# Attention step of a vision tower laid out anew: v products three heads late, two banks for the sums of o

## The chip, the cores and the metric

The kernel runs on one core of one Trainium2 chip. The metric is the device time of one execution in microseconds (us). Before the change the median of three runs is 1473.96 us (1473.09 to 1474.56).

## The reference, cut to what matters

Sixteen images are cut into 245 tokens of 192 features. They pass two transformer layers with a local mask, then a causal attention layer with LoRA weights, then a quantised feed-forward block. The change touches only the three attention layers. Each computes, for 12 heads of 16 features:

```python
xn = _ln(h, ln1_w[l], ln1_b[l])
qkv = (xn @ qkv_w[l].T).reshape(B, N, 3, H, hd)
attn = jnp.einsum('bhnd,bhmd->bhnm', q, k) * (scale * temp[l])
attn = jnp.where(mask[None, None], attn, -1000000000.0)
attn = jax.nn.softmax(attn, axis=-1)
o = jnp.einsum('bhnm,bhmd->bhnd', attn, v).transpose(0, 2, 1, 3).reshape(B, N, Dd)
h = h + o @ proj_w[l].T + proj_b[l]
```

## The kernel before, in words

**Numbers.** Every matmul operand is split into a high and a low half-precision part, so one product is three matmuls (`parts`, L1002). The high part is cast by ScalarE (ACT), the low part is a subtraction on VectorE (DVE), or on GpSimd (POOL) for the probabilities.

**A step.** An attention layer is a software pipeline of steps n = -1 to 16 (`attention_steps`, L142). Step n works on four images at once: n+3 is normalised, n+2 (`ahead`) gets its q and k, n+1 (`next_one`) gets its row maxima and its v, n (`current`) gets its probabilities and sums, and n-1 (`done`) is normalised, turned and projected. Each engine has its own hand-written order of a step; semaphores join them. The text calls image n+2's q and k product "the qk of n+2", and so on.

**The 12 slots of PE** (`step`, L1200). Slot hd issues `prob_product(n, hd)` (L1145: scores with keys on the partitions, two matmuls of 176 columns, in the causal layer a mask matmul and two more) and `max_product(n+1, hd)` (L1118: the same scores turned round, for the row maxima). Both write two banks in turn, so PE can be two heads ahead of ACT (the exponentials, L603, two per head) and of DVE (the maxima, L825, one reduction per head, two in the causal layer). Between the slots lie `attend(n, hd)` (L1163: 12 matmuls of 17 columns, 9 in the causal layer, into the bank `attended`, one column of which sums the probabilities), which waits for POOL's subtraction of that head (`split_probs`, L477); `qk` (L1090: 6 + 12 matmuls); `values` (L1110: 12); `project` (L1193: 12); `x_turn` (L1075) and `o_turn` (L1187), four transposes each; and `max_turn` (L1134). Before the change `attend(n, hd)` stands behind slot hd+2, so two slots behind its own product. `x_turn` and `o_turn` share the bank `turn`; `max_turn` writes into `work[1]`, which `qk` and `values` also use.

**The way of the maxima.** The maxima of 8 and then of 4 heads (g = 0 and 1) are scaled by DVE (`set_max`, L835), turned by PE (`max_turn`), copied by DVE (`max_row`, L842) and sent by the DMA queue of SyncE (SP) into a row of qT (`row_of_maxima`, L414). `prob_product(n, 0)` waits for the row of g = 0, `prob_product(n, 8)` for that of g = 1.

**The queue of SP** (L421). In each step, in this order: six transfers `spread(n+1, 1)`, the row of maxima (n, 1), two transfers `save(n+2)` which write q and k to DRAM, six transfers `spread(n+2, 0)` which read them back head by head, and the row of maxima (n+1, 0). SP waits in order, so whatever stands behind a waiting entry waits too:

```python
if within(n + 1): spread(l, n + 1, 1 - b, 1)
if within(n): row_of_maxima(l, n, b, 1)
if within(n + 2):
    save(l, n + 2, b)
    spread(l, n + 2, b, 0)
if within(n + 1): row_of_maxima(l, n + 1, 1 - b, 0)
```

`save` waits for both casts and both subtractions of that image's q and k (L396), `spread` for the landed save and for the products that still read the target (L405).

Of the kernel before, what the change touches and what calls it, by code (L numbers as in the profile page):

```python
# [41 lines left out]
C = 96  # L42
# [15 lines left out]
PB = 4  # L58
# [106 lines left out]
def tower(nc, ctx, keep, a, h, ident32):  # L165
# [72 lines left out]
    hid_banks = [[max_scores[0], max_scores[1], work[1]], [prob_scores[0], prob_scores[1], attended]]  # L238
# [94 lines left out]
    def raw_count(i):  # L333

        return sum(16 * (2 if preps[j][2] in ("proj", "fc1", "lora_in", "lora_out") else 1)
                   for j in range(i % 3, i + 1, 3))

# [101 lines left out]
    def _(pool):  # L439
# [36 lines left out]
        def attention(l, following):  # L476
# [11 lines left out]
            def step(n, b):  # L488
# [15 lines left out]
        def mlp(l, following):  # L504
# [6 lines left out]
            def run():  # L511
# [5 lines left out]
                following["norm"](0)  # L517
                split_hidden(IMAGES - 1, 1)
                following["norm"](1)
# [10 lines left out]
    def _(act):  # L530
# [34 lines left out]
        def turned_halves(t):  # L565

            return (turn[0:C, :].rearrange("p (c n) -> p c n", c=2), t[0:C, :, 0, :])

        def norm_apply(stage, n, b):
# [3 lines left out]
            for t in range(2):  # L573
                act.activation(xn[b][:, t * D:(t + 1) * D], h[:, n, t * D:(t + 1) * D], ACT.Identity,  # L574
                               bias=shift[b][:, t:t + 1], scale=rstd[b][:, t:t + 1]).then_inc(xn_ready, 1)

        def x_high(stage, n, b):
            act.wait_ge(x_turned, count(norms[stage], 1, n, 1))
            place, hi = turned_halves(xT[b])
            act.activation(hi, place, ACT.Copy).then_inc(xT_hi, 1)  # L580

        def attention(l, following):
            def o_high(n):
                act.wait_ge(o_turned, count(l, 1, n, 1))
                place, hi = turned_halves(oT)
# [30 lines left out]
            def step(n, b):  # L616
                far, ahead, next_one, done = n + 3, n + 2, n + 1, n - 1
                has_ahead, has_next, has_current, has_done = (within(m) for m in (ahead, next_one, n, done))
                if has_ahead:
                    x_high(att_stage[l], ahead, b)  # L620
                elif following and ahead < IMAGES + 2:
                    x_high(att_stage[l] + 1, ahead - IMAGES, b)
                if has_current:
                    exponentials(n, 0)
                    exponentials(n, 1)
                if has_ahead:
                    qk_high(ahead, b, 0)
                if has_current:
                    exponentials(n, 2)
                if has_ahead:  # L630
                    qk_high(ahead, b, 1)
                if has_current:
                    exponentials(n, 3)
                    exponentials(n, 4)
                if has_next:
                    values(next_one, 1 - b)
                if has_current:
                    exponentials(n, 5)
                if has_done:
                    o_high(done)  # L640
                if has_current:
                    exponentials(n, 6)
                if within(far):
                    norm_apply(att_stage[l], far, 1 - b)
                elif following and far < IMAGES + 2:
                    norm_apply(att_stage[l] + 1, far - IMAGES, 1 - b)
                if has_current:
                    for hd in range(7, HEADS):
                        exponentials(n, hd)
# [6 lines left out]
            return dict(norm=lambda m: norm_apply(att_stage[l], m, m), start=start,  # L656
                        run=lambda: attention_steps(act, -1, step))

        def mlp(l, following):
# [7 lines left out]
            def run():  # L667
                gelu(0, 0)
                with act.Fori(0, (IMAGES - 2) // 2) as i:
                    for u in range(2):  # L670
                        gelu(i * 2 + u + 1, 1 - u)
                        norm_apply(mlp_stage[l], i * 2 + u + 2, u)
                        x_high(mlp_stage[l], i * 2 + u + 2, u)
                following["norm"](0)
                gelu(IMAGES - 1, 1)
                following["start"]()
                following["norm"](1)
# [3 lines left out]
        def start(first):  # L681
            first["norm"](0)
            first["start"]()
            first["norm"](1)
# [5 lines left out]
    def _(dve):  # L690
# [98 lines left out]
        def x_out(stage, n, b):  # L789
# [3 lines left out]
            dve.tensor_tensor(xT[b][0:C, :, 1, :], turn[0:C, :].rearrange("p (c n) -> p c n", c=2), xT[b][0:C, :, 0, :],  # L793
                              ALU.subtract).then_inc(xT_ready, 1)

        def attention(l, following):
            stage = att_stage[l]

            def o_out(n):
                dve.wait_ge(oT_hi, count(l, 1, n, 1))  # L800
                dve.tensor_tensor(oT[0:C, :, 1, :], turn[0:C, :].rearrange("p (c n) -> p c n", c=2), oT[0:C, :, 0, :],
# [40 lines left out]
            def max_row(m, b, g):  # L842
# [3 lines left out]
                dve.tensor_copy(offset_row[g][:, :], work[1].bitcast(F16)[0:n, 0:P]).then_inc(max_out, 1)  # L846

            def normalise(n, b):
                sums = attended[:, 0:2 * HEADS * (HD + 1)].rearrange("p (g d) -> p g d", d=HD + 1)
# [7 lines left out]
            def step(n, b):  # L857
# [6 lines left out]
                has_norm, has_x = (within(m) or (following and m < IMAGES + 2) for m in (far, ahead))  # L864
                if has_current:
                    max_row(n, b, 1)
                if has_x:
                    x_out(*image_of(ahead), b)
                if has_next:
                    maxima(next_one, 1 - b, 0)  # L870
                    maxima(next_one, 1 - b, 1)
# [4 lines left out]
                if has_ahead:  # L876
                    qk_low(ahead, b, 0)
                if has_next:
                    maxima(next_one, 1 - b, 2)
                if has_norm:  # L880
                    norm_stats(*image_of(far), 1 - b)
                if has_next:
                    maxima(next_one, 1 - b, 3)
                if has_ahead:
                    qk_low(ahead, b, 1)
                if has_next:
                    maxima(next_one, 1 - b, 4)
# [1045 lines left out]
```

## Time and profile before

| | |
|---|---|
| median of three runs | 1473.96 us |
| the profiled execution | 1471.1 us, span on the chip 1469.3 us, mean granted PE clock 0.899 |
| attention layers | about 166 to 420, 570 to 840, 1005 to 1275 us |
| MLP layers between them | about 420 to 550 and 840 to 975 us |
| feed-forward block | from about 1275 us |

The span starts with the first instruction. In the timeline a line gives the start in us, the duration, the engine (PE matmul, DVE, ACT, POOL; SPq is the queue of SP), the source line, out<-in by the program's names, the count of merged instructions, and in brackets the idle time before it with what ended it. Instructions overlap at their ends, so the distance between starts is the cost of one in a run of them, and not its duration.

### The profile page before, as it was taken

To read this page: it belongs to the slowest core of one execution; us is meant where nothing else is said; L and a number is where in the kernel's file an instruction comes from. 1 tells how busy PE (TensorE), PEld (TensorE's weight loads), DVE (VectorE), ACT (ScalarE), POOL (GpSimd) and SP (SyncE) were. 2 spreads that over 40 slices of the span, in tenths; PEclk is the share of its full clock that TensorE was granted. 3 is DMA by queue.
4 is the path that set the end of the run, shared out by engine and by line. 5 is a ranking of instruction groups with operands and counts; after the bars stand their busy time and mean duration, and the time that the engine had idled before them with its cause. 6 is when DMAs were issued, how large, how long until landed. Compare 5 with 4: busy or idle time off the path is not lost. (4 is left out here: it accounts for less than half of the span.)

```text
span 1469.3 us, 42776 instructions
## 1 busy us (share of the span) xinstructions
PE 1155.8 (79%) x15133; PEld 965.5 (66%) x15133; DVE 884.5 (60%) x2279; ACT 845.2 (58%) x1867; POOL 750.2 (51%) x930
## 2 busy tenths in 40 slices
PE   3875889988879996888888879988989898633650
PEld 2654677777768885777777768876777777512240
DVE  3543566776634444667767344446777767467986
ACT  2343677777744443777777534335777777542862
POOL 3331566666655551666666545534666666621030
PEclk9978898999989998999999879999999999755885
DMA  7541221122100002221222000001212111110002
GB/s 230 178 139 60 65 60 57 54 65 63 36 2 0 0 0 66 67 59 55 60 64 62 7 1 0 0 28 56 66 58 61 54 58 57 26 29 1 0 1 82
DMA packets 121010, 74.35 MB, mean 51 GB/s; under 512 B 14524, under 2 KB 117694, under 8 KB 120933
## 3 DMA queue, kind: packets, MB, share of 16 engines
q1 hardware_dynamic: 120932, 73.33, 16.6%
q8 instruction: 48, 0.79, 0.2%
q14 instruction: 30, 0.24, 0.0%
HBM read 51.09 MB, written 21.88 MB: 50 GB/s over the span
## 5 line engine op out<-in xcount | busy, mean ns | idle before, releaser
L482 POOL TENSOR_TENSOR prob_parts<-probs,prob_parts 128x352 f16<-128x352 f32 x384 | 320.5, 851 | 203.6 <-ACT prob_parts L611 202.9
L608 ACT ACTIVATE probs<-prob_scores 128x352 f32<-128x352 f32 (+1 forms) x576 | 273.4, 475 | 76.4 <-PE prob_scores L1158 72.3
L1182 PE MATMUL attended<-v,prob_parts 128*128 128x17 f16 x6336 | 249.6, 172 | 69.3 <-POOL prob_parts L482 48.5
L1182 PEld LDWEIGHTS attended<-v,prob_parts 128*128 128x128 f16 x6336 | 221.0, 97 | 116.0 <-POOL prob_parts L482 79.3
L829 DVE TENSOR_REDUCE row_max<-max_scores 128x2 f32<-128x352 f32 x384 | 193.5, 517 | 90.1 <-PE max_scores L1129 89.8
L485 POOL TENSOR_TENSOR prob_parts<-probs,prob_parts 128x384 f16<-128x384 f32 x192 | 171.9, 912 | 98.1 <-ACT prob_parts L614 96.4
L1129 PE MATMUL max_scores<-kT,qT 128*128 128x176 f16 (+2 forms) x1152 | 189.9, 249 | 16.5 <-DMA kT<-qk_saved 12.9
L1158 PE MATMUL prob_scores<-qT,kT 128*128 128x176 f16 (+2 forms) x1152 | 190.2, 248 | 1.9 <-ACT prob_parts L611 1.9
L611 ACT ACTIVATE prob_parts<-prob_scores 128x352 f16<-128x352 f32 x384 | 180.7, 471 | 0.0
L508 POOL TENSOR_TENSOR pixel_parts<-hid,pixel_parts 128x490 f16<-128x490 f32 x96 | 113.8, 1213 | 42.7 <-DVE pixel_parts L925 42.7
L1086 PE MATMUL work<-xT,qkv_w 96*128 96x256 f16 (+1 forms) x864 | 119.2, 287 | 12.2 <-DVE xT L793 12.1
L1129 PEld LDWEIGHTS max_scores<-kT,qT 128*128 128x128 f16 x1152 | 107.5, 100 | 22.5 <-DMA kT<-qk_saved 13.4
L793 DVE TENSOR_TENSOR xT<-turn,xT 96x512 f16<-96x512 f32 x80 | 54.9, 687 | 105.9 <-ACT xT L580 105.9
L580 ACT ACTIVATE xT<-turn 96x512 f16<-96x512 f32 x80 | 47.4, 592 | 107.7 <-PE turn L1048 107.7
L1086 PEld LDWEIGHTS work<-xT,qkv_w 96*128 96x128 f16 (+1 forms) x864 | 81.6, 102 | 34.6 <-issue 19.1
L1315 PE MATMUL work<-fc_w,pixel_parts 128*128 128x192 f16 x1080 | 103.2, 252 | 1.3 <-DVE h L806 1.3
L1158 PEld LDWEIGHTS prob_scores<-qT,kT 128*128 128x128 f16 x1152 | 91.9, 98 | 9.1 <-ACT prob_parts L611 2.9
L1315 PEld LDWEIGHTS work<-fc_w,pixel_parts 128*128 128x128 f16 x1080 | 94.2, 100 | 3.4 <-DVE h L806 2.0
L1018 PE MATMUL work<-patch_w,pixel_parts 128*128 128x192 f16 x576 | 62.7, 272 | 42.4 <-DVE row_bias L700 24.4
L614 ACT ACTIVATE prob_parts<-prob_scores 128x384 f16<-128x384 f32 x192 | 95.2, 496 | 0.0
L574 ACT ACTIVATE xn<-h,shift,rstd 128x192 f32 (+1 forms) x160 | 78.7, 547 | 26.5 <-DVE shift L786 26.2
L1018 PEld LDWEIGHTS work<-patch_w,pixel_parts 128*128 128x128 f16 x576 | 54.0, 108 | 48.0 <-issue 43.2
(216 smaller groups left out, 2152.9 us busy)
## 6 DMA issues: line engine op xcount, KB each, us to landing
qk_saved<-stage_hi SPq DMA_DIRECT2D x48, 192.0 KB, 2.1
qk_saved<-stage_lo SPq DMA_DIRECT2D x48, 192.0 KB, 2.3
qT<-qk_saved SPq DMA_DIRECT2D x144, 64.0 KB, 2.4
kT<-qk_saved SPq DMA_DIRECT2D x144, 64.0 KB, 2.6
pixels<-in_pixels SPq DMA_DIRECT2D x8, 768.0 KB, 4.8
hid<-in_pixels SPq DMA_DIRECT2D x8, 768.0 KB, 5.9
qT<-qk_saved SPq DMA_DIRECT2D x144, 32.0 KB, 1.8
kT<-qk_saved SPq DMA_DIRECT2D x144, 32.0 KB, 1.8
```

The costliest lines, as they stand in the source:

```text
L482: pool.tensor_tensor(local_view(lo), probs[hd % PB][:, 0:2 * WIDE].rearrange("p (a c) -> p a c", a=2), local_view(hi), ALU.subtract).then_ ...
L485: pool.tensor_tensor(lo[:, 0:3 * P], probs[hd % PB][:, :], hi[:, 0:3 * P], ALU.subtract).then_inc(probs_lo, 1)
L508: pool.tensor_tensor(hid_parts[b][:, 1, 2 * g:2 * g + 2, 0:N], hid[b][:, 2 * g:2 * g + 2, 0:N], hid_parts[b][:, 0, 2 * g:2 * g + 2, 0:N], ...
L608: act.activation(probs[hd % PB][:, 0:width], scores[:, 0:width], ACT.Exp, scale=1 / SS).then_inc(exp_done, 1)
L611: act.activation(local_view(hi), scores[:, 0:2 * WIDE].rearrange("p (a c) -> p a c", a=2), ACT.Exp, scale=1 / SS).then_inc(exp_done, 1)
L829: dve.tensor_reduce(row_max[b][:, :, hd], scores[:, 0:2 * WIDE].rearrange("p (t k) -> p t k", t=2), AX.X, ALU.max).then_inc(max_done, 1)
L1018: pe.matmul(dst, lhsT=pixel_parts[b][:, x, c, t * P:(t + 1) * P], rhs=patch_w[:, c, w, :], start=(c == 0 and x == 0 and w == 0), stop=False)
L1086: last = pe.matmul(dst, lhsT=qkv_w[l][0:rows, c, w, tile * P:(tile + 1) * P], rhs=xT[b][0:rows, c, x, :], start=(c == 0 and x == 0 and w = ...
L1129: last = pe.matmul(dst[:, at:at + n], lhsT=qT[b][:, hd, t * P:(t + 1) * P], rhs=kT[b][:, hd, k:k + n], start=(l < DEPTH), stop=True, skip_ ...
L1158: last = pe.matmul(dst[:, at:at + w], lhsT=kT[b][:, hd, t * P:(t + 1) * P], rhs=qT[b][:, hd, q:q + w], start=(l < DEPTH), stop=True, skip_ ...
L1182: last = pe.matmul(out[:, t, hd, :], lhsT=pr[:, x, col:col + P], rhs=v[b][:, w, kt, hd, :], start=first_part, stop=True, skip_group_check= ...
L1315: pe.matmul(dst, lhsT=hid_parts[b][:, x, c, t * P:(t + 1) * P], rhs=fc2_w[l][:, c, w, :], start=(c == 0 and x == 0 and w == 0), stop=False)
```

## The change

It lays the attention step out anew on PE, ACT, DVE and POOL. SP's code isn't changed. `attend` goes three slots behind its product (`LAG = 3`), ahead of the slot's products and without the last three heads, which go into slots 0 to 2 of the next step; PB, the number of buffers for probabilities, goes from 4 to 6. The sums of o have two banks, `attended[0]` and `attended[1]`, the latter being what was `turn`. `max_turn` writes into whichever of them is idle, and its second part (n, 1) moves from the start of the step to behind slot 4. x is turned in `work[1]`, one step earlier (image n+3 behind slot 9), o in `work[0]`. `qk`, `values` and `project` are cut in parts that lie in different gaps. DVE's order changes with it; above all `max_row(n, 1)` goes from the step's start to behind `qk_low(n+2, 1)`, and `normalise` behind the fourth maximum. The cut diff:

```diff
-PB = 4
+PB = 6
+LAG = 3
-    attended = bank("attended")
+    attended = [bank("attended"), turn]
...
 # POOL, step
-                    split_probs(n, 0, 1, 2, 3)
+                    split_probs(n, 0, 1)
                 if has_x:
                     rstd_of(x_stage, x_image, 1 - b)
-                    split_probs(n, 4, 5, 6, 7, 8, 9, 10, 11)
+                    split_probs(n, 2, 3, 4, 5, 6, 7, 8, 9, 10, 11)
...
 # ACT, step (after)
+                slots(0, 1)
                 if has_ahead:
                     qk_high(ahead, b, 0)
+                slots(2, 3)
                 if has_ahead:
                     qk_high(ahead, b, 1)
+                slots(4, 5)
+                if has_done:
+                    o_high(done)
                 if has_next:
                     values(next_one, 1 - b)
+                slots(6, 7)
+                if has_x:
+                    norm_apply(x_stage, x_image, 1 - b, 0)
+                slots(8)
+                if has_x:
+                    norm_apply(x_stage, x_image, 1 - b, 1)
+                slots(9)
+                if has_x:
+                    x_high(x_stage, x_image, 1 - b)
+                slots(10, 11)
...
 # DVE, step (after; slots are the maxima of image n+1)
+                slots(0, 1)
+                if has_norm:
+                    norm_stats(*image_of(far), 1 - b)
+                slots(2)
+                if has_ahead:
+                    qk_low(ahead, b, 0)
+                slots(3)
                 if has_done:
                     normalise(done, 1 - b)
...
+                slots(4)
                 if has_ahead:
                     qk_low(ahead, b, 1)
+                if has_current:
+                    max_row(n, b, 1)
+                slots(5)
                 if has_norm:
                     norm_shift(*image_of(far), 1 - b)
+                slots(6)
                 if has_done:
                     o_out(done)
+                slots(7)
                 if has_next:
                     set_max(next_one, 1 - b, 0)
+                    v_low(next_one, 1 - b)
+                slots(8, 9)
+                if has_next:
                     max_row(next_one, 1 - b, 0)
+                slots(10)
+                if has_norm:
+                    x_out(*image_of(far), 1 - b)
+                slots(11)
                 if has_done:
                     residual(done)
                 if has_next:
                     set_max(next_one, 1 - b, 1)
...
 # PE, max_turn
-                if g == 0:
-                    pe.wait_ge(v_lo, count(l, 1, m, 1))
-                else:
-                    pe.wait_ge(max_out, count(l, 2, m, 1))
+                if g == 1:
+                    need(pe, o_ready, count(l, 1, m, 0))
...
-                pe.transpose(work[1].bitcast(F16)[0:2 * (hi - lo), 0:P], offset[b][:, 2 * lo:2 * hi],
+                place = attended[b if g == 0 else 1 - b]
+                pe.transpose(place.bitcast(F16)[0:2 * (hi - lo), 0:P], offset[b][:, 2 * lo:2 * hi],
...
 # PE, step (after)
                 def slot(hd):
+                    if has_done and hd < LAG:
+                        attend(done, 1 - b, hd - LAG + HEADS)
+                    if has_current and hd >= LAG:
+                        attend(n, b, hd - LAG)
                     if has_current:
                         prob_product(n, b, hd)
                     if has_next:
                         max_product(next_one, 1 - b, hd)
+                slot(0)
+                if has_ahead:
+                    qk(ahead, b, 0)
+                slot(1)
+                if has_ahead:
+                    qk(ahead, b, 1)
+                slot(2)
...
+                    qk(ahead, b, 2)
+                slot(3)
...
+                    values(next_one, 1 - b, 0)
+                slot(4)
                 if has_current:
                     max_turn(n, b, 1)
                 if has_next:
+                    values(next_one, 1 - b, 1)
                 slot(5)
                 if has_done:
                     o_turn(done, 1 - b)
                 slot(6)
                 slot(7)
                 slot(8)
                 if has_next:
                     max_turn(next_one, 1 - b, 0)
+                if has_done:
+                    project(done, 0)
                 slot(9)
...
+                if has_far:
+                    x_turn(n, far, 1 - b)
...
                 slot(10)
+                if has_done:
+                    project(done, 1)
                 slot(11)
```

At the joints of the layers the normalisation, turn and cast of image 1 move from step -1 into the start of the layer, ahead of work of the last MLP image.

## Rows read from the trace of the kernel before

**Rows 1.** Windows: length, then busy us (x instructions) of PE, PEld, DVE, ACT, POOL, clock, DMA.
```profile
172.70:390.03 217.33, 190.49 (x3172) 162.70 (x3170) 151.63 (x378) 159.28 (x404) 140.81 (x183) 0.94 0.20 60
595.28:810.90 215.62, 185.34 (x3172) 158.83 (x3170) 151.36 (x378) 158.98 (x404) 140.80 (x183) 0.97 0.21 60
1022.66:1247.52 224.86, 203.03 (x3013) 173.89 (x3010) 160.96 (x528) 166.88 (x401) 149.44 (x181) 1.00 0.20 58
```
**Rows 2.** Windows: one step of layer 0 at full clock, and its step 14.
```profile
306.86:323.32 16.46, 13.85 (x246) 11.95 (x245) 11.61 (x30) 12.20 (x31) 10.83 (x15) 1.00 0.20 60
390.03:403.90 13.87, 11.28 (x220) 9.64 (x218) 9.49 (x26) 10.58 (x28) 10.10 (x14) 0.99 0.01 3
```
**Rows 3.** Waits, 172.70 to 390.03 us: us in total, times, longest.
```profile
PE attended L1182 <- POOL prob_parts L482: 18.5, 50, 0.5
```
**Rows 4.** Timeline, PE, one step of layer 0: run-on products.
```profile
306.21 0.83 PE L1086 MATMUL work<-xT,qkv_w 96*128 96x256 f16 x6 [0.56 <-DVE xT L793]
306.88 0.32 PE L1158 MATMUL prob_scores<-qT,kT 128*128 128x176 f16 x2
...
309.66 0.31 PE L1129 MATMUL max_scores<-kT,qT 128*128 128x176 f16 x2
...
310.42 1.16 PE L1056 MATMUL work<-qkv_w,xT 96*128 96x192 f16 x12
311.42 0.45 PE L1182 MATMUL attended<-v,prob_parts 128*128 128x17 f16 x12
...
312.02 0.60 PE L1048 MATMUL turn<-ident,o 128*96 128x128 f32 x4
312.46 0.46 PE L1182 MATMUL attended<-v,prob_parts 128*128 128x17 f16 x12
```
**Rows 5.** Timeline, DVE, the same step.
```profile
304.28 0.21 DVE L846 COPY offset_row<-work 8x128 f16<-8x128 f16 x1 [0.77 <-PE work L1142]
...
306.86 0.29 DVE L851 RECIPROCAL recip<-attended 128x24 f32<-128x24 f32 x1
...
307.66 0.41 DVE L812 TENSOR_TENSOR stage_lo<-work,stage_hi 128x256 f16<-128x256 f32 x1
...
310.01 0.53 DVE L829 TENSOR_REDUCE row_max<-max_scores 128x2 f32<-128x352 f32 x1 [0.58 <-PE max_scores L1129]
310.45 0.68 DVE L815 TENSOR_TENSOR stage_lo<-work,stage_hi 128x512 f16<-128x512 f32 x1
311.05 0.52 DVE L829 TENSOR_REDUCE row_max<-max_scores 128x2 f32<-128x352 f32 x1
```
**Rows 6.** Timeline, SP's queue, the same step.
```profile
302.62 1.25 SPq L411 DMA_DIRECT2D qT<-qk_saved  x3
...
305.41 0.67 SPq L418 DMA_DIRECT2D qT<-offset_row  x1
311.36 0.38 SPq L400 DMA_DIRECT2D qk_saved<-stage_hi  x1
311.79 0.48 SPq L401 DMA_DIRECT2D qk_saved<-stage_lo  x1
```
**Rows 7.** DMA issues, 300 to 390 us: median us from issue to landing.
```profile
qk_saved<-stage_lo SPq DMA_DIRECT2D x5, 192.0 KB, 2.3
qT<-offset_row SPq DMA_DIRECT2D x6, 4.0 KB, 2.0
```
**Rows 8.** Timeline, PE and DVE, a causal step: a maximum, then a whole slot.
```profile
1112.42 0.27 PE L1072 MATMUL max_scores<-causal_max,identb 128*128 128x256 bf16 x1
1112.69 0.38 PE L1182 MATMUL attended<-v,prob_parts 128*128 128x17 f16 x9
...
1112.89 0.29 DVE L832 TENSOR_REDUCE row_max<-max_scores 128x1 f32<-128x128 f32 x1 [0.69 <-PE max_scores L1129]
...
1113.42 0.68 DVE L815 TENSOR_TENSOR stage_lo<-work,stage_hi 128x512 f16<-128x512 f32 x1
...
1113.46 1.16 PE L1056 MATMUL work<-qkv_w,xT 96*128 96x192 f16 x12
```

More of the change, by code:

```diff
@@ L336, in raw_count, with x_place @@
                    for j in range(i % 3, i + 1, 3))
+    def x_place(stage, image):
+        first = isinstance(image, int) and image < 2
+        return work[1] if first == (stage in mlp_stage) else turn
     bias_users = [i for i, p in enumerate(preps) if p[2] in ("qkv", "fc1", "lora_in", "lora_out")]
@@ L862, in image_of, with slots @@
                     return (att_stage[l], m) if within(m) else (att_stage[l] + 1, m - IMAGES)
[L864 to L871, printed above, removed]
+                has_norm = has_far or (following and far < IMAGES + 2)
+                def slots(*hds):
+                    if has_next:
+                        for hd in hds:
+                            maxima(next_one, 1 - b, hd)
+                slots(0, 1)
[5 more added lines that the diff above has]
+                slots(3)
                 if has_done:
@@ L1073, in diagonal, with x_turn, first_turn @@
                           start=True, stop=True)
[L1075 removed]
+            def x_turn(n, m, b):
                 pe.wait_ge(xn_ready, count(s_norm, 2, m, 2))
[L1078 to L1080 removed]
+                pe.wait_ge(v_lo, count(l, 1, n, 2))
+                turn_x(work[1], xn[b], x_turned)
+            def first_turn(m):
+                pe.wait_ge(xn_ready, count(s_norm, 2, m, 2))
+                need(pe, xT_ready, count(s_norm, 1, m, 0))
+                turn_x(turn, xn[m], x_turned)
             def turned_product(dst, b, tile):
@@ L1252, in step @@
                     following["ahead"](6)
-                if has_current:
-                    attend(n, b, 4)
                 slot(7)
-                if has_done:
-                    project(done)
-                if has_current:
-                    attend(n, b, 5)
                 slot(8)
@@ L1287, in x_turn, with first_turn @@
                 need(pe, xT_ready, count(s_norm, 1, m, 0))
-                turn_x(xn[b], x_turned)
+                turn_x(turn, xn[b], x_turned)
+            def first_turn(n, m, b):
+                pe.wait_ge(xn_ready, count(s_norm, 2, m, 2))
+                pe.wait_ge(v_lo, count(l, 1, n, 2))
+                turn_x(work[1], xn[b], x_turned)
             def fc1(m, b, groups=range(3)):
@@ L1331, in run @@
                         fc1(n + 2, u)
-                fc2(IMAGES - 2, 0, between=following["x_turn"])
-                following["qk"](0)
-                following["qk"](1)
-                fc2(IMAGES - 1, 1)
-            return dict(ahead=ahead, second=lambda: fc1(1, 1), run=run)
+                fc2(IMAGES - 2, 0, between=lambda: following["x_turn"](0))
+                for t in range(3):
+                    following["qk"](t)
+                fc2(IMAGES - 1, 1, between=lambda: following["x_turn"](1))
+            return dict(x_turn=first_turn, ahead=ahead, second=lambda: fc1(1, 1), run=run)
         def start(first):
-            first["x_turn"]()
-            first["qk"](0)
-            first["qk"](1)
+            first["x_turn"](0)
+            for t in range(3):
+                first["qk"](t)
+            first["x_turn"](1)
         run_phases(attention, mlp, start)
```

219 lines of the change are left out of this document (81 added, 138 removed).

## The prediction

> **What bounds the kernel now.** I read the windows first: each goes from the normalise of image 0 to that of image 13 in one attention layer, so it holds 13 steps [rows 1]. A step takes 217.33 / 13 = 16.72 us in layer 0, 16.59 in layer 1 and 17.30 in the causal layer. At full clock a local step takes 16.46 [rows 2]. No engine fills it: PE is busy for 13.85 of 16.46, ACT 12.20, DVE 11.61, POOL 10.83, and matmuls overlap, so even PE's share is flattering. A run of engines that are each three quarters busy points to waits that take turns. The view of waits and PE's timeline name them: `attend` waits for POOL's subtraction, 18.5 us in 13 steps or 1.4 a step [rows 3]; qk waits .56 for the cast and subtraction of x that was turned only at the start of the same step [rows 4]. What PE needs by itself comes from distances in run-on stretches [rows 4]: a full slot (attend, prob, max) 312.02 - 311.42 = .60, of which a prob alone is about .15; six matmuls of qk .67; values or project 1.00; a turn .44. The two turns of maxima are single transposes, by a quarter of a turn .11 each. A step is 12 x .60 + 3 x .67 + 2 x 1.00 + 2 x .44 + .2: 12.3 us. So 4.1 us of a local step are PE's waits.
>
> **What the change does to them.** (1) attend three slots back: POOL has one slot more, and the 1.4 us go. The number of products is the same, so PE's 12.3 stay. (2) x is turned a step earlier, behind slot 9, and the .56 at qk go. (3) The extra work of PE is spread over the gaps, so ACT and DVE starve less. (4) PB = 6 adds two clears to POOL at the start, ahead of a wait for ACT: nothing. (5) The turn of x moves into `work[1]` and waits for `v_low`; the turn of maxima (n, 1) waits for the normalise of n-1, as its bank holds those sums. Both stand in PE's queue, and everything behind them waits: I make it some tenths of a us each, covered by the wait that follows.
>
> **The new wait: SP's queue.** SP's code is the same, but two things that it waits for move. The row of maxima (n, 1) was ready soon after a step's start and is now made behind slot 4, after `qk_low(n+2, 1)`; in SP's queue it stands in front of the save of n+2. Behind the save stand six spreads, and behind these the row of maxima (n+1, 0), for which slot 0 of the next step waits. That is a closed loop of one step. Counted from prob(n, 0) at PE, local layers:
> - PE to the product of maximum 3: prob 0, three full slots and three parts of qk, .15 + 3 x .60 + 3 x .67 = 3.96 [rows 4]. Maximum 3 starts .35 after its product (309.66 to 310.01) [rows 4, 5]: 4.31.
> - DVE in order, by distances [rows 5]: a maximum .44, normalise .80 (306.86 to 307.66), a maximum .44, the long qk_low .60, the copy of the maxima .21: 6.80. Maximum 4 is not late: its product comes 1.1 us after that of maximum 3 (half of values and a slot), before normalise ends.
> - SP: the row issues in .67 [rows 6]; from what released it to the save's issue .23 (qk_low ends at 310.45 + .68 = 311.13, issue at 311.36) [rows 5, 6]; its second half .43 later: 8.13. It lands 2.3 after its issue [rows 7]: 10.43.
> - SP: reaction .23 again, six spreads with what follows 305.41 - 302.62 = 2.79 [rows 6], then the row lands after 2.0 [rows 7]: 15.45. PE's reaction no row shows; between 0 and the .23 of SP I take .15.
>
> The loop makes 15.6 us. The loop of the causal layer differs in a slot of 1113.46 - 1112.69 = .77 and a prob of about a third of it, .27, a start of the maximum .47 after its product and a maximum of 1113.42 - 1112.89 = .53 [rows 8]: .27 + 3 x .77 + 2.01 + .47 + .53 + .80 + .53 + .60 + .21 = 7.7, and 8.8 for the rest: 16.5 us. PE's own work (12.3, causal 12 x .77 + 5.1 = 14.3) with the waits of (5) ends before that, so PE stands at prob 0 for about 1 us a step. The bound of each reaction (0 to .23, twice) and of the distances gives about .45 either way.
>
> The waits of (5) cost nothing on top as long as the loop is longer than the rest; without that cover they would be a few tenths each.
>
> **Clock.** Layers 0 and 1 have a granted clock of .94 and .97, the causal layer 1.00 [rows 1]; the two levels are 1.2 and 2.4 GHz, so some of each local window ran at the lower. That cost 217.33 - 13 x 16.46 = 3.4 and 1.6 us [rows 1, 2]. In the new loop only 3.96 of 15.6 us are PE's; I keep half, 2.5 us. The Trainium skill ("TensorE: Matmul & The Clock Gate", section "A second HAM failure mode: psum-queue depth-cycling") says that small idle gaps between groups of matmuls can make the clock swing between its levels. By it a new stop at prob 0 in each step would cost more than this term; that is the third rival.
>
> **The sum.** 13 steps: 217.33 - 202.8 = 14.5, 215.62 - 202.8 = 12.8, 224.86 - 214.5 = 10.4, less 2.5 of clock: 35.2. Step 14 has no save and no spread; it takes 13.87 now [rows 2]. There the loop is PE to the product of maximum 9 (.30 + 9 x .60 + 1.00 + .44 + .50 + .22 = 7.9, and about .9 of waits of (5)), then .35 + .44 + .21 + 2.0 + .15: 12.0, and 13.5 with causal slots: saves 1.9 + 1.9 + .4 = 4.2. Between the layers the order moves by about one normalisation, which nothing in the rows prices; I take 0, and 3 us a joint either way. Sum 39.4: the profiled execution of 1471.1 us (span 1469.3 and 1.8 around it) becomes 1431.7. It lies 2.9 under the median of the runs, so the forecast for the median is 1435.
>
> **Rivals.**
> - *SP's loop doesn't bind, PE does.* If rows and saves overlap better than I read, PE's 12.3 and half of the present waits, 2.1, give 14.4; causal 14.3 + half of 3.0 gives 15.8. Saved: 13 x (2.3 + 2.2 + 1.5) + 4 = 82; 1392. For it: no engine is full. Against it: each link of the loop has its row, and the queue is strict.
> - *The loop is as long as the step now.* If DVE's stretch up to the copy, or SP's six issues, take .8 more, nothing is won: about 1471.
> - *The clock falls at the start of the step (slower).* PE stands at prob 0, and what follows, 3.96 us, is the only PE work in the loop. If the clock is at 1.2 GHz there, the step takes 15.6 + 4.0 = 19.6. The gain of all the rest is 42 us over 26 local steps, so from about two local steps in five on (42 / 26 / 4.0) it is lost; at every second step the local mean is 17.6 and the time 1471.1 + 26 x (17.6 - 16.65) - 10.4 - 4.2 = 1481, 1484 for the median. For it: the local layers, with PE busy for 190 of 217 us, show the low level now, the causal one, with 203 of 225, doesn't [rows 1]. Against it: the same products in a shorter step, and idle now cut in many pieces, leave PE no emptier. The rule named under the clock speaks for this rival; the rows bear it out in the local layers alone, and mildly.
>
> **How the numbers follow.** The forecast gets .62, with 40 loops of plus or minus .45 us its own range is 1417 to 1453. PE as the bound gets .18, the loop as long as now .08, the clock .12. The range reaches to the first two rivals: 1392 to 1470; most of the clock's case and the far side of the PE case are left out. A measurement of this kernel can tell about 0.2% (3 us) from no change. Faster by more than that: .62 + .18 = .80; within it .07; slower .13, the clock's case and a rest of the second.
>
> **What would show it.** Right: local steps near 15.6 and causal ones near 16.5, by the distance of normalises; PE's wait at prob 0 put down to the DMA of the row of maxima, about 1 us a step; the save issued right behind the row of maxima (n, 1); the six spreads right behind the landed save, and the row (n+1, 0) right behind these, with its copy on DVE done before. attend's waits for POOL near zero. Wrong: steps under 15 us, SP idle ahead of the row (n+1, 0); or granted clocks under .9 in attention with products of qk at twice their distance.

## The result, and the profile after

The median goes from 1474.91 us (8 runs) to 1465.4 us (8 runs, 1457.5 to 1470.12): 9.5 us less. The ratio that the record forms from all runs is 0.9925 with an interval of 0.9896 to 0.9954, so 0.75% faster. The forecast was 1435. The range held the time, the size was off by 30 us. The profiled execution of after is the longest of its eight, 1470.1 us (span 1468.3), and that of before, 1471.1 us, lies 3.8 under the median of its runs, so the two traces, 1469.3 and 1468.3, show a gain of only 1.0 us; the numbers below that are worked out from the two traces are in all about 8.5 us less kind to the change than the medians.

What the change was to remove is gone. In the groups of the whole kernel after, `attend` waits 6.0 and 3.5 us for everything (before, 18.5 us for POOL in one layer's window alone [rows 3]), and the wait that the forecast named stands at the product of prob:

```profile
L1202 PE MATMUL attended<-v,prob_parts 128*128 128x17 f16 x3168 | 124.1, 171 | 3.5 <-POOL prob_parts L488 2.4 <-POOL prob_parts L491 0.3
L1202 PE MATMUL turn<-v,prob_parts 128*128 128x17 f16 x3168 | 123.3, 171 | 6.0 <-POOL prob_parts L488 3.0 <-POOL prob_parts L491 2.2
...
L1181 PE MATMUL prob_scores<-qT,kT 128*128 128x176 f16 (+2 forms) x1152 | 187.4, 245 | 44.3 <-DMA qT<-offset_row 39.1 <-ACT prob_parts L616 5.1
```

The same windows as [rows 1], from the normalise of image 0 to that of image 13, after the change (stretch, its length, busy time of each engine with its instructions, granted clock, DMA share, GB/s):

```profile
184.98:393.26 208.28, 176.90 (x3154) 157.53 (x3153) 155.61 (x377) 158.48 (x404) 141.59 (x181) 0.97 0.21 62
601.76:810.18 208.42, 176.86 (x3154) 157.54 (x3153) 155.63 (x377) 158.48 (x404) 141.43 (x182) 0.97 0.21 62
1033.69:1250.56 216.87, 195.52 (x2997) 175.17 (x2996) 161.72 (x523) 165.61 (x400) 151.11 (x179) 0.99 0.21 60
```

They are 9.1, 7.2 and 8.0 us shorter, 24.2 in all, and 1.0 is left at the end of the kernel. So most of the gain was given back outside these windows. I cut each layer anew, at the products of prob 0: from the end of the work before (the normalise of image 15 of the previous layer, or the start) to prob (0, 0); steps 0 to 3; steps 4 to 13; from prob (14, 0) to the last normalise. (The cuts of after lie .2 us ahead of these events, so its first window is .2 short; the others keep their length.) Layer 0 of the kernel before, in this cut:

```profile
0.00:155.82 155.82, 96.31 (x763) 75.47 (x764) 65.88 (x105) 50.01 (x61) 44.50 (x45) 0.87 0.46 147
155.82:220.76 64.94, 56.04 (x951) 48.26 (x949) 44.44 (x111) 48.09 (x122) 43.38 (x56) 0.94 0.21 61
220.76:387.69 166.93, 146.58 (x2441) 125.42 (x2440) 116.68 (x290) 122.42 (x310) 108.30 (x140) 0.94 0.20 60
387.69:419.41 31.72, 27.29 (x461) 23.21 (x460) 13.06 (x32) 21.73 (x55) 20.82 (x26) 0.85 0.02 5
```

and of the kernel after:

```profile
0.00:163.35 163.35, 100.47 (x759) 78.61 (x760) 65.55 (x104) 50.03 (x61) 44.80 (x47) 0.83 0.45 140
163.35:233.18 69.83, 58.64 (x940) 50.94 (x937) 45.89 (x112) 48.60 (x123) 43.65 (x56) 0.88 0.19 56
233.18:389.53 156.35, 134.14 (x2440) 120.15 (x2440) 120.13 (x291) 122.12 (x310) 110.03 (x141) 1.00 0.22 63
389.53:418.72 29.19, 26.26 (x470) 23.62 (x471) 13.17 (x33) 21.14 (x54) 20.94 (x27) 0.88 0.04 10
```

The same windows in all three layers, after less before, beside what the prediction makes of each stretch (15.6 or 16.5 us a step, 4.2 for the end, nothing for the way to the first prob):

| stretch | layer 0 | layer 1 | causal | sum | predicted |
|---|---|---|---|---|---|
| to prob (0, 0) | +7.5 | +2.4 | +5.3 | +15.3 | 0 |
| steps 0 to 3 | +4.9 | +4.5 | +4.4 | +13.8 | -6.0 |
| steps 4 to 13 | -10.6 | -8.4 | -7.8 | -26.8 | -28.3 |
| from step 14 | -2.5 | +1.5 | -2.2 | -3.2 | -4.2 |

The reader sees a loop that came out as worked out and at full clock (1.00, where before it had .94), and two stretches ahead of it that eat the gain. The first steps have a granted clock of .88. Steps 1, 2 and 3 take 18.25, 18.04 and 18.25 us there, then step 4 takes 15.66.

**The loop, link by link.** Step 8 of layer 0. On PE (start, duration, line; in brackets the idle time before it), the two products of prob 0:

```profile
295.82 0.32 PE L1181 MATMUL prob_scores<-qT,kT 128*128 128x176 f16 x2 [1.05 <-DMA qT<-offset_row]
...
311.41 0.32 PE L1181 MATMUL prob_scores<-qT,kT 128*128 128x176 f16 x2 [1.08 <-DMA qT<-offset_row]
```

on SP's queue in between:

```profile
302.71 0.67 SPq L424 DMA_DIRECT2D qT<-offset_row  x1
303.71 0.38 SPq L406 DMA_DIRECT2D qk_saved<-stage_hi  x1
304.14 0.48 SPq L407 DMA_DIRECT2D qk_saved<-stage_lo  x1
306.48 1.27 SPq L417 DMA_DIRECT2D qT<-qk_saved  x3
307.79 1.38 SPq L417 DMA_DIRECT2D kT<-qk_saved  x3
309.29 0.54 SPq L424 DMA_DIRECT2D qT<-offset_row  x1
```

Counted from 295.82: the first row issues at 6.89, the save's second half at 8.32 (predicted 8.13), the first spread at 10.66 (predicted 10.43 + .23), the row (n+1, 0) at 13.47 (13.45), the next prob 0 at 15.59 (15.6). PE stands 1.05 us at prob 0, as foreseen.

**The slow steps.** PE's products of prob 0 and of qk in steps 1 to 4 of layer 0 (each qk line is six matmuls):

```profile
178.85 0.32 PE L1181 MATMUL prob_scores<-qT,kT 128*128 128x176 f16 x2 [1.33 <-DMA qT<-offset_row]
179.24 0.82 PE L1104 MATMUL work<-xT,qkv_w 96*128 96x256 f16 x6
180.75 1.48 PE L1104 MATMUL work<-xT,qkv_w 96*128 96x256 f16 x6
...
197.10 0.32 PE L1181 MATMUL prob_scores<-qT,kT 128*128 128x176 f16 x2 [2.22 <-DMA qT<-offset_row]
197.59 1.48 PE L1104 MATMUL work<-xT,qkv_w 96*128 96x256 f16 x6
...
233.39 0.32 PE L1181 MATMUL prob_scores<-qT,kT 128*128 128x176 f16 x2 [1.16 <-DMA qT<-offset_row]
233.76 0.82 PE L1104 MATMUL work<-xT,qkv_w 96*128 96x256 f16 x6
```

After a stop of 2.22 us (2.03 in the step behind it) the six matmuls take 1.48 us from the first group on; after one of 1.33 us the second group falls to it; after one of 1.16 us they take .82. That is the third rival, in three steps of each local layer and two of the causal one instead of in every second step. In step 3 the clock alone does it: nothing is late on SP's queue, but the long low cast of q and k ends 9.3 us after prob 0, where it ends 6.7 us after it in step 4.

### The profile page after: what moved, and what is told of

It is laid out like the page before. It is cut to its first block and busy times, and to the rows that moved or that the text cites. A ratio compares the mean times of both kernels' runs of the same rounds, so it can differ in the third digit from the quotient of the medians.

```text
span 1468.3 us, 42772 instructions
## 1 busy us (share of the span) xinstructions
PE 1143.9 (78%) x15133; PEld 977.4 (67%) x15133; DVE 897.1 (61%) x2279; ACT 843.8 (57%) x1867; POOL 757.3 (52%) x932
## 5 line engine op out<-in xcount | busy, mean ns | idle before, releaser
L839 DVE TENSOR_REDUCE row_max<-max_scores 128x2 f32<-128x352 f32 x384 | 199.7, 521 | 157.2 <-PE max_scores L1151 156.0
L1104 PE MATMUL work<-xT,qkv_w 96*128 96x256 f16 (+1 forms) x864 | 135.3, 300 | 4.4 <-DVE xT L803 4.4
L1202 PE MATMUL turn<-v,prob_parts 128*128 128x17 f16 x3168 | 123.3, 171 | 6.0 <-POOL prob_parts L488 3.0
L1202 PEld LDWEIGHTS turn<-v,prob_parts 128*128 128x128 f16 x3168 | 118.1, 96 | 14.7 <-POOL prob_parts L488 7.3
L1202 PEld LDWEIGHTS attended<-v,prob_parts 128*128 128x128 f16 x3168 | 120.1, 97 | 11.6 <-POOL prob_parts L488 6.9
L1202 PE MATMUL attended<-v,prob_parts 128*128 128x17 f16 x3168 | 124.1, 171 | 3.5 <-POOL prob_parts L488 2.4
L1181 PEld LDWEIGHTS prob_scores<-qT,kT 128*128 128x128 f16 x1152 | 83.8, 96 | 52.5 <-ACT prob_parts L616 29.5
L1104 PEld LDWEIGHTS work<-xT,qkv_w 96*128 96x128 f16 (+1 forms) x864 | 90.4, 107 | 19.4 <-DVE xT L803 4.9
L842 DVE TENSOR_REDUCE row_max<-max_scores 128x1 f32<-128x128 f32 x192 | 55.0, 286 | 78.2 <-PE max_scores L1151 77.1
L579 ACT ACTIVATE xn<-h,shift,rstd 128x192 f32 (+1 forms) x160 | 86.2, 562 | 27.2 <-DVE shift L795 27.2
```

The costliest lines, as they stand in the source:

```text
L839: dve.tensor_reduce(row_max[b][:, :, hd], scores[:, 0:2 * WIDE].rearrange("p (t k) -> p t k", t=2), AX.X, ALU.max).then_inc(max_done, 1)
L1104: last = pe.matmul(dst, lhsT=qkv_w[l][0:rows, c, w, tile * P:(tile + 1) * P], rhs=xT[b][0:rows, c, x, :], start=(c == 0 and x == 0 and w = ...
L1181: last = pe.matmul(dst[:, at:at + w], lhsT=kT[b][:, hd, t * P:(t + 1) * P], rhs=qT[b][:, hd, q:q + w], start=(l < DEPTH), stop=True, skip_ ...
L1202: last = pe.matmul(out[:, t, hd, :], lhsT=pr[:, x, col:col + P], rhs=v[b][:, w, kt, hd, :], start=first_part, stop=True, skip_group_check= ...
```

## The experiments

Two kinds of question: is the step set by SP's loop, and what lengthens the layer's start? Each kernel was timed in three rounds against the kernel before on the same chip. Ratios are to the kernel before; the change itself stands at 0.9925.

| kernel | median us | ratio, interval | steps 4 to 13, local / causal |
|---|---|---|---|
| the change | 1465.4 | 0.9925, 0.9896 to 0.9954 | 15.6 / 16.5 |
| e1 save first | 1425.3 | 0.9661, 0.9618 to 0.9705 | 14.7 / 15.75 |
| e2 eight products at prob 0 | 1450.7 | 0.9827, 0.9798 to 0.9857 | 15.6 / 16.6 |
| e3 joint put back | 1458.3 | 0.9892, 0.9864 to 0.9921 | 15.6 / 16.5 |
| e4 save first, four products | 1422.0 | 0.9646, 0.9629 to 0.9662 | 14.7 / 16.1 |
| e5 two steps written out | 1480.6 | 1.0044, 1.0017 to 1.0071 | 15.6 / 16.4, from step 6 or 5 on |
| e6 e5 with eight products | 1454.0 | 0.9862, 0.9828 to 0.9896 | 15.6 / 16.6, from step 5 on |
| e7 e2 and e3 | 1447.9 | 0.9819, 0.9788 to 0.9850 | 15.5 / 16.6 |
| e8 e1, e3, four products in the local layers | 1416.9 | 0.9603, 0.9576 to 0.9630 | 14.75 / 15.7 |

**e1: the save ahead of the row of maxima (n, 1) in SP's queue.** It takes one row (.67 and its reaction) out of the loop.

```diff
-                if within(n):
-                    row_of_maxima(l, n, b, 1)
                 if within(n + 2):
                     save(l, n + 2, b)
+                if within(n):
+                    row_of_maxima(l, n, b, 1)
+                if within(n + 2):
                     spread(l, n + 2, b, 0)
```

> Only the queue of SP is changed against the changed kernel: the save of image n+2 goes ahead of the row of maxima (n, 1). Theory of the loop: the save issues at 6.9 us after prob 0 and not 7.7, so everything behind it up to the next prob 0 comes .85 earlier: local steps at full clock 14.7 to 14.8 (15.6 in the changed kernel), causal 15.6 (16.45), and the wait of PE at prob 0 shrinks from about 1.1 to about .3 us; the time about 1435. Rival, PE or another engine bounds the step near 15.6 and the wait at prob 0 is a by-product: the steps stay within .2 of 15.6 and 16.45, the time near 1465. Whether steps 1 to 3 of each layer stay slow at a low clock is open here: with the shorter stop the theory of the clock expects fewer of them.

Two steps of layer 0 and one of the causal layer, windows of e1:

```profile
224.97:239.73 14.76, 13.44 (x246) 12.02 (x244) 11.92 (x30) 12.23 (x32) 10.96 (x14) 1.00 0.23 67
239.73:254.43 14.70, 13.43 (x246) 12.03 (x244) 11.84 (x30) 12.16 (x32) 10.99 (x14) 1.00 0.23 67
1043.37:1059.13 15.76, 15.01 (x235) 13.58 (x233) 12.59 (x42) 12.89 (x32) 11.77 (x15) 1.00 0.21 63
```

The step follows SP's order by the amount that the loop says: .9 us in the local layers, .7 in the causal one. PE's work in them is the same (13.4 us busy at 15.66 and at 14.76). The loop is shown, and the rival that PE is the bound falls. The time is 10 us under the 1435 that was expected from the loop: in the traces steps 4 to 13 are 23.0 us shorter than in after, and steps 0 to 3 another 16.1, as fewer of them fall to half clock.

**e2: eight throw-away products of 256 columns ahead of the wait at prob 0,** into the bank that prob 0 then overwrites. PE is kept at work while it would stand; its wait for the bank moves ahead of them, and nothing else changes.

```diff
+                dst = prob_scores[hd % 2]
+                need(pe, exp_done, count(l, 2 * HEADS, n, 2 * hd - 2))
                 if hd == 0:
+                    for _ in range(8):
+                        pe.matmul(dst[:, 0:NP], lhsT=identb[:, :], rhs=causal_prob[:, :], start=True, stop=True)
                     pe.wait_ge(max_in[0], count(l, 16, n, 16))
...
-                need(pe, exp_done, count(l, 2 * HEADS, n, 2 * hd - 2))
-                dst = prob_scores[hd % 2]
```

> Eight throw-away matmuls of 256 columns (.9 us at full clock) stand ahead of each wait of prob 0 for the row of maxima, in the bank that prob 0 then overwrites; nothing else differs from the changed kernel. Theory of the clock: steps 1 to 3 of each layer take 17.8 to 20 us there because PE stands still at prob 0, its clock falls to 1.2 GHz and the products of qk behind it take twice as long; with the stop filled, the clock stays at 1.00 and these steps take 15.6 to 15.8 (causal 16.5): about 7 us less in layers 0 and 1 and 5 in the causal layer, some 20 in all, a time near 1446. The steps at full clock stay at 15.6 and 16.45. Rival, these steps are slow for another reason (transfers at the start of a layer) and the clock only follows: they stay at 18 or more, and the time stays near 1465 or rises by up to 5.

Steps 0 to 3 of layer 0 in e2, then steps 4 to 13 as one window:

```profile
159.98:175.46 15.48, 14.17 (x215) 12.12 (x213) 10.11 (x25) 11.87 (x30) 10.96 (x14) 0.86 0.18 52
175.46:192.41 16.95, 14.30 (x252) 12.65 (x252) 12.01 (x30) 12.21 (x31) 11.01 (x15) 1.00 0.22 61
192.41:208.11 15.70, 14.24 (x252) 12.62 (x252) 11.34 (x29) 12.21 (x31) 10.34 (x14) 1.00 0.23 66
208.11:223.65 15.54, 14.24 (x254) 12.66 (x252) 11.93 (x31) 12.21 (x31) 10.94 (x15) 1.00 0.22 64
223.65:381.55 157.90, 143.07 (x2522) 126.56 (x2520) 120.48 (x292) 122.12 (x310) 110.42 (x141) 1.00 0.22 63
```

More work on PE makes the kernel 14.7 us faster: the clock of layer 0 is at 1.00 from step 1 on and steps 2 and 3 drop from 18 to 15.6. That the half clock was a cost, and not only a companion, is shown. In the traces, 17.2 us apart, 11.9 of the gain lie in steps 0 to 3 and 4.5 from step 14 on; 4.3 lie on the ways to prob (0, 0), which the products don't touch, and steps 4 to 13 give 3.2 back. But step 1 still takes 16.95 us at full clock, and steps 1 and 2 of the causal layer take 19.3 and 19.2. The DMA view shows what goes with it. In step 1 of layer 1 (17.2 us), the 5 us around the save:

```profile
q8 instruction: 1, 0.02, 1.7%
...
qk_saved<-stage_lo SPq DMA_DIRECT2D x1, 192.0 KB, 3.9
```

and the same 5 us of step 2 (15.7 us):

```profile
q14 instruction: 1, 0.01, 0.5%
...
qk_saved<-stage_lo SPq DMA_DIRECT2D x1, 192.0 KB, 2.3
```

In step 1 a transfer of instructions, .02 MB in one packet, takes 1.7% of 16 engines over 5 us, that is 1.4 us of one of them, and the save's second half lands after 3.9 us instead of 2.3. That is a pattern: from step 4 to step 12 of after, every save's second half is followed by the first spread 2.34 to 2.36 us later; the gaps of 3 us or more in after, e1, e2 and e4 lie in steps 0, 1, 2 and 13 (and one, in e4, ahead of the causal layer's first step), which are those whose code runs for the first time (0 and 13 are written out, 1 and 2 are the loop's first pass), and each has a transfer of 8 or 16 KB of instructions within its moments. Not each such transfer makes a save late: 24 of 46 that have one in these four traces land in 3 us or more.

The save isn't the only link that it meets. In layer 1 of after no save lands late, and steps 1 to 3 are as slow as in layer 0. There a transfer of 16 KB lies beside the last three spreads of steps 1 and 2, and SP takes 2.39 and 2.51 us to issue them instead of the 1.38 above (one of the three takes 1.45 and 1.56 us instead of .43):

```profile
609.13 2.39 SPq L417 DMA_DIRECT2D kT<-qk_saved  x3
...
627.04 2.51 SPq L417 DMA_DIRECT2D kT<-qk_saved  x3
```

And in step 10 of layer 0 of e2, in the middle of the loop, one lies beside the row of maxima, which lands after 3.4 us instead of 2.0 (330 to 335 us):

```profile
q8 instruction: 1, 0.02, 1.9%
...
qT<-offset_row SPq DMA_DIRECT2D x1, 4.0 KB, 3.4
```

That step takes 16.95 us at full clock, its neighbours 15.6. Whether the transfer shares a way with the data or SP waits for its own code isn't shown.

**e3: the joint.** The change moves `norm(1)` of the next layer ahead of the last hidden layer's work on POOL, ACT and DVE. e3 puts it behind again, and restores the order at the start of layer 0 too. DVE's part at the joint:

```diff
                 following["norm"](0)
-                following["norm"](1)
                 hidden_high(IMAGES - 1, 1)
                 following["x_out"](0)
                 residual(IMAGES - 2)
+                following["norm"](1)
                 following["low"](0)
```

> Against the changed kernel only the joints of the layers are put back: the normalisation of image 1 goes behind the last hidden layer's work again on POOL, ACT and DVE. Theory of the joint: the 2.4 and 5.3 us that the changed kernel loses between the end of one attention layer and the first prob of the next come in part from the 2.1 us of normalisation in front of the last casts of the hidden layer, so the first save of layers 1 and 2 comes about 2 us earlier, and the time falls by 4 to 6 us, to about 1460. Rival, the loss is PE's clock in these stretches: no change that the runs can tell, under 2 us.

DVE at the joint of layers 0 and 1, in after (L795 is the end of a normalisation's statistics, L936 the cast of the last hidden layer, L825 the low cast for which the first save of layer 1 waits):

```profile
543.61 0.16 DVE L795 SCALAR_TENSOR_TENSOR shift<-moments,rstd 128x2 f32<-128x2 f32 x1 [1.08 <-POOL rstd L480]
...
545.78 0.16 DVE L795 SCALAR_TENSOR_TENSOR shift<-moments,rstd 128x2 f32<-128x2 f32 x1 [1.08 <-POOL rstd L480]
547.45 2.12 DVE L936 CAST pixel_parts<-hid 128x490 f16<-128x490 f32 x3 [1.52 <-ACT hid L671]
...
553.05 0.69 DVE L825 TENSOR_TENSOR stage_lo<-work,stage_hi 128x512 f16<-128x512 f32 x1 [1.11 <-ACT stage_hi L599]
```

and in e3:

```profile
540.91 0.16 DVE L794 SCALAR_TENSOR_TENSOR shift<-moments,rstd 128x2 f32<-128x2 f32 x1 [1.08 <-POOL rstd L480]
542.59 2.13 DVE L935 CAST pixel_parts<-hid 128x490 f16<-128x490 f32 x3 [1.52 <-ACT hid L672]
...
549.08 0.68 DVE L824 TENSOR_TENSOR stage_lo<-work,stage_hi 128x512 f16<-128x512 f32 x1
```

The second normalisation, with its own 1.08 us of waiting for POOL, stands between the first and the cast: 3.84 us from the one to the other in place of 1.68. At the low cast 1.3 of these 2.2 us are left (9.44 us behind the first normalisation, 8.17 in e3). At prob (0, 0) nothing is: this way takes 161.6 us in after and 162.1 in e3. The ways at the start of layer 0 and at the next joint are 3.3 and 4.6 us shorter, so the three are 7.4 shorter in all (488.4 against 495.7). The median is 7.1 us less, 5 by the ratios, whose intervals overlap. So the joint as a cause is argued; no run shows it clear of noise.

**e4: e1 with four throw-away products.**

> The save ahead of the row of maxima (n, 1), and four throw-away matmuls ahead of the wait at prob 0. If both theories hold the gains add: local steps 14.8 from step 1 on, causal 15.6, no half clock in steps 1 to 3; about 1465 - 33 - 22 = 1410 to 1420. If only the loop holds, 1435; if only the clock, 1446.

The local steps keep e1's 14.7 and few early steps are slow, but in the causal layer the products lie on the path (16.13 a step against 15.75), and the gain over e1 is 3.4 us, with intervals that overlap. The time lies above the 1410 to 1420 expected if the gains add.

**e5: steps 1 and 2 written out ahead of the loop,** on all engines, with the same work. It moves the first pass of the loop's code to steps 3 and 4.

```diff
-    for n in range(first, 1):
+    for n in range(first, 3):
         step(n, n % 2)
-    with engine.Fori(0, (IMAGES - 4) // 2) as i:
-        for u in (1, 2):
+    with engine.Fori(0, (IMAGES - 6) // 2) as i:
+        for u in (3, 4):
             step(i * 2 + u, u % 2)
```

> Steps 1 and 2 are written out in all engines ahead of the loop, which then runs over steps 3 to 12; the work is the same. In every run so far a save of q and k that landed in 3 us or more after its issue (2.34 us otherwise) had an instruction transfer of 8 or 16 KB on a DMA ring in the same moments, and these come where code runs for the first time. Theory code loads: the first pass of the loop body is now steps 3 and 4, so late landings (3 us or more) go on into steps 3 and 4, the stop at prob 0 stays over 2 us there, the half clock goes on, and the slow steps (17.5 us or more in the local layers) are 1 to 4 or 5 in place of 1 to 3: two more steps of about 2.5 us per layer, 1475 to 1482. Rival, layer start: the slow steps belong to the filling of the pipeline and end at step 4 as now: 1463 to 1468.

Steps 2 to 6 of layer 0 in e5:

```profile
194.61:212.18 17.57, 14.95 (x244) 13.08 (x244) 12.09 (x29) 12.25 (x31) 11.03 (x14) 0.90 0.21 60
212.18:229.19 17.01, 13.44 (x244) 12.02 (x244) 11.98 (x29) 12.24 (x31) 10.96 (x14) 0.99 0.21 60
229.19:249.38 20.19, 16.10 (x244) 13.83 (x244) 12.09 (x29) 12.25 (x31) 11.06 (x14) 0.84 0.18 50
249.38:266.40 17.02, 14.76 (x244) 12.96 (x244) 11.88 (x29) 12.25 (x31) 10.85 (x14) 0.91 0.21 60
266.40:282.12 15.72, 13.45 (x244) 12.02 (x244) 11.98 (x30) 12.25 (x31) 10.94 (x15) 1.00 0.21 62
```

The slow steps now last to step 5 in the local layers and to step 4 in the causal one, two more than in after, and in layer 0 saves land late in steps where after has none (the gap is 3.72 us at 220.52 and 4.12 at 240.19; in layer 1 no save of steps 1 to 4 lands in 3 us or more). The kernel is 15 us longer than the change and slower than the kernel before. So how long the start stays slow goes with the first pass of the code, and that filling the pipeline alone sets it falls. Filling isn't excluded for the first stop: PE has no finished image to sum, turn and project in step 0 (215 matmul records against 252 in e2's windows above), and in layer 1 of after a step 0 of 15.29 us ends in the longest stop of that layer, 2.66 us.

**e6: the same on e2.**

> The same on the kernel with eight throw-away matmuls ahead of prob 0, where the clock is full from step 1 on (1450.7). Theory code loads: of steps 1 to 4 some more take about 17 us (local) or 18 to 19 (causal) at full clock, each with a save that lands in 3.3 to 4 us and an instruction transfer beside it: one or two more per layer of 1.3 to 2 us each, 1454 to 1460. Rival, layer start: steps 3 and 4 are at 15.6 and 16.56 as before, 1449 to 1452.

Steps 1 to 4 of layer 0 take 16.18, 16.25, 16.71 and 16.26 us at full clock, those of the causal layer 17.25, 17.64, 17.83 and 17.86 (16.57 from step 5 on). In layer 1 step 3 still fell to half clock (18.01 us at .91). Steps 3 and 4, which e2 has at 15.6 and 16.6, are now slow at full clock, so the code loads show by themselves, without the clock. What they cost in all is less sure: 3.3 us over e2 by the medians, just under what was expected, with intervals that overlap; the same edit cost 15 with a clock that falls.

**e7: e2 and e3 together,** SP's order as in the change.

> The two costs that the prediction left out taken away together, with SP's order as the change has it: eight throw-away matmuls, and the normalisation of image 1 of the next layer put back behind the last hidden layer's work. If clock (14.7 us by itself) and joint (7 us by itself) are all that is missing apart from the code loads, 1441 to 1446, that is within 10 us of the forecast of 1435. If the two overlap (the joint's cost was clock too), 1447 to 1451.

The second case by its median: 2.8 us under e2, not 7, with intervals that overlap. So no run shows that the joint's gain adds to e2's. That both edits take away in part the same low clock is one reading of it; the other is that e3's gain was less than its median says.

**e8: the best of these,** e1's order, the joint put back, four throw-away products in the local layers alone.

> The save ahead of the row of maxima (n, 1), four throw-away matmuls in the local layers alone, and the normalisation of image 1 put back. From 1422.0 of the kernel with save first and four matmuls: less 7 us for the joint and about 5 us for the matmuls in the causal layer (16.13 a step with them, 15.75 without): 1409 to 1416. If the causal layer without them falls to half clock in its first steps, as with save first alone, 1414 to 1420.

1416.9 us, 4.0% under the kernel before and 3.3% under the change. Just above the first expectation: step 2 of layer 0 still fell to half clock (17.65 us), and so did step 0 of the others.

## Why the prediction was right and wrong

**Right: what bounds the step.** The loop over SP's queue, 15.6 and 16.5 us, measured 15.6 and 16.45, with each link within .2 us of its place. `attend`'s waits went, the wait at prob 0 came at 1.05 us, and the order of SP's entries was the one foreseen. The waits of (5) cost nothing in the loop. "No engine is full" was no argument for the first rival: busy shares don't show a loop that runs through three engines and two landings; adding up its links does. The last step with a full load, 14, takes 11.6 to 11.7 us between normalises in e2, where 12.0 and 13.5 were predicted, so the 4.2 us for it were rather low at full clock; in after itself, with half clock there in the local layers, it takes 13.0, 13.1 and 11.7.

**Wrong: the term of the clock.** The step was "In the new loop only 3.96 of 15.6 us are PE's; I keep half, 2.5 us." In steps 4 to 13 nothing of it was left: those windows have a granted clock of 1.00. But in steps 0 to 3 it fell to .88, and e2 puts the half clock at 14.7 us by the medians. The prediction priced an average over a layer. What went with it in the local layers of after is the length of the stop at prob 0: behind those of 1.0 to 1.2 us PE stayed at 2.4 GHz, behind those of 1.5 to 2.7 us, and one of 1.33, it went to 1.2 GHz. The length alone doesn't decide it, though: in e5 the matmuls of qk still took .82 us behind stops of 1.64 us (step 3 of layer 0) and 2.08 us (step 3 of layer 1). And since PE's first 4 us of a step stand inside the loop, half clock there makes the loop longer and the next prob 0 comes late too. The rule of the Trainium skill that spoke for the third rival ("TensorE: Matmul & The Clock Gate", section "A second HAM failure mode: psum-queue depth-cycling": small idle gaps between groups of matmuls make the clock swing) agrees with steps 1 to 3, and not with steps 4 to 13, where PE stands about 1.1 us in each step and the clock stays at 1.00. The rival's mechanism was right, its place was the layer's start and not every second step. The chance of .12 went with a loss of time, which didn't come.

**Wrong: a loop taken as running from its first step.** The sum has 13 steps at the steady distance. Steps 1 to 3 of the local layers took about 18 us, 1 and 2 of the causal layer 20.1 and 18.1. Part is the clock, part is code: with a transfer of instructions beside it the save's landing comes up to 1.1 us late in after and 1.6 in e2, or an issue of SP takes 1 us longer, and the change had just put both on the path. Before, with the same kind of transfers (a gap of 3.9 us in causal step 1), the step was 17.4 like its neighbours, as nothing waited. The Trainium skill ("Runtime: NRT & Kernel Launch", section "Instruction fetch mechanics") says that instructions are refilled in blocks of 16 KiB and that crossing a block is mostly hidden, and that kernels prefer full unrolling where possible. The size agrees with the .02 MB packet. The rest doesn't here: step 10 of e2 shows 1.4 us of a transfer unhidden, and with two more steps written out the kernel took 15 us longer.

**Wrong: the joints at 0.** The step was "Between the layers the order moves by about one normalisation, which nothing in the rows prices; I take 0, and 3 us a joint either way." Between the two traces the ways to prob (0, 0) grow by 7.5, 2.4 and 5.3 us. Part of that is luck of the executions: of the 7.5 in layer 0, 3.6 are there at the last patch product (125.28 against 121.66 us), in code that the change leaves as it is, and the kernels with the change's joint issue that product at 121.9 to 125.3 us. The three ways together, to the first product of prob 0, take 480.5 us before; 488.5 to 496.0, mean 492.6, in the six kernels that have the change's joint, after's being the longest; 487.8 to 491.3, mean 489.2, in the three that have it put back. So the term was not 0: 12 us by these means against the one trace of before, which is a short one. The moved normalisation makes about 3 of them by the same means, and e3's own gain isn't clear of noise. For that part a price was to be had: in the trace of before a normalisation at this joint, with its wait for POOL, takes 2.1 us of DVE (540.36 to 542.44). The cause of the rest stays open. In e7 the ways are 1.7, 4.8 and .8 us longer than before, the 4.8 in a stretch with a granted clock of .91 where the kernel before has .94. What moves the clock in the MLP layers wasn't tried.

**The balance.** Forecast 1435, a ratio of .974 to the kernel before; the change with most of the half clock and the joint taken away, e7, stands at .982. Its trace lies 14 us above the 1431.7 forecast for the profiled execution: 7.3 us on those ways, 3.9 in steps 0 to 3 and 5.8 in steps 4 to 13 (single steps of 16 to 18 us, in the local layers 12 and 13), less 3.6 for the better end. The chances put .62 on the loop and .12 on the clock as if one excluded the other; both came, one behind the other.

## What to carry to other kernels

When a change moves a DMA's landing onto the path of a step, add up the loop through the queue link by link: it gave the steady step to .1 us here, and showed that one entry's place in SP's queue is worth .9 us a step. Then cost the first pass separately: a stop that the steady loop keeps short is longer where code is new and landings are late, and TensorE lost its clock behind such a stop, which made the next one long as well. Throw-away products in a stop that is there anyway are free as long as they end before the wait does (e2's local steps stay at 15.6 us), and cost what outlasts it where they don't (.38 us a step in the causal layer of e4).

## What was not expected of the hardware

Work added to the engine that the step waits for made the kernel faster: eight products ahead of prob 0, 14.7 us. Transfers of instructions and late data go together: with one of 16 KB in its moments a save of 192 KB landed in up to 3.9 us instead of 2.3 in e2, a row of 4 KB in 3.4 instead of 2.0, and an issue of SP took 1.5 us instead of .43. In what way a layer leaves the half clock isn't settled in detail: in after it is left one step behind the first pass of the loop's code, though step 3 has no late save and shows a granted clock of .83; e5, with the first pass two steps later, left it two steps later.
